# Two early steps multiplied in fp32, rounded products ahead of the waits for remainders, and the causal mask moved to GpSimd

**Trace summary.** One profiled execution on the slowest core, in us unless ns is written; L12 is line 12 of the kernel. 1 busy time (PEld: TensorE's weight loads), 2 busy tenths in 40 slices (PEclk: granted clock), 3 DMA queues, 4 the chain that ended last, 5 costly groups with the idle time before them and its releaser, 6 DMA issues.

```text
span 217.6 us, 4025 instructions; the slowest of 8 cores (216.2 to 217.6 us)
## 1 busy us (share of the span) xinstructions
PE 209.7 (96%) x1470; PEld 185.5 (85%) x1470; DVE 149.3 (69%) x370; ACT 111.3 (51%) x224; POOL 76.8 (35%) x66
## 2 busy tenths in 40 slices
PE   7989999999999999999999999988999999999995
PEld 2768999999999999999889997776776678888894
DVE  2558884665578877787567777879997766654342
ACT  2578876962262573454762351561899922332220
POOL 8235999988005223222302324220203003224220
PEclk9999999999999999999999999999999999999999
DMA  5999998000000000000001000000000000000000
GB/s 130 295 283 343 317 339 293 9 3 0 0 3 0 0 5 0 3 0 0 0 3 48 5 0 3 0 3 0 0 0 0 3 2 0 3 24 2 0 3 24
DMA packets 5492, 11.67 MB, mean 54 GB/s; under 512 B 736, under 2 KB 2144, under 8 KB 5472
## 3 DMA queue, kind: packets, MB, share of 16 engines
q1 hardware_dynamic: 5040, 11.14, 16.3%
q10 hardware_dynamic: 432, 0.26, 0.6%
HBM read 11.14 MB, written 0.26 MB: 52 GB/s over the span
## 4 chain that ended last, share of the span: by engine, by line
PE 77%; DVE 6%; DMA 5%; ACT 4%; issue 2%; SPq 2%; DVEq 1%; POOL 1%; ACTq 0%
PE acc L562 5%; PE acc L563 5%; PE acc L564 5%; PE g_ps L472 5%; PE g_ps L474 5%; PE g_ps L473 5%; DMA w_in<-in_w 5%; PE bank L453 3%; PE acc L497 2%; PE acc L499 2%; PE acc L498 2%; DVE bank L1003 2%; PE t_ps L453 2%; PE u_ps L472 2%; PE t_ps L474 2%
## 5 line engine op out<-in xcount | busy, mean ns | idle before, releaser
L1079 POOL TENSOR_TENSOR hid<-hid,spread 128x512 f32<-128x512 f32 x12 | 16.2, 1354 | 55.7 <-DVE hid L859 41.9
L1068 POOL TENSOR_TENSOR w_lo<-w_in,w_hi 128x768 fp32r<-128x768 f32 x17 | 32.2, 1917 | 8.8 <-ACT w_hi L704 8.8
L1087 POOL TENSOR_TENSOR hid<-hid,R 128x512 f32<-128x512 f32 x12 | 15.9, 1323 | 47.3 <-DVE hid L884 43.0
L562 PE MATMUL acc<-w_hi,h_hi 128*128 128x256 f32 x96 | 27.7, 288 | 0.0
L472 PE MATMUL g_ps<-xt_hi,w_hi 128*128 128x256 f32 x92 | 26.5, 288 | 0.9 <-ACT hid L725 0.7
L563 PE MATMUL acc<-w_lo,h_hi 128*128 128x256 f32 x96 | 27.1, 282 | 0.0
L564 PE MATMUL acc<-w_hi,h_lo 128*128 128x256 f32 x96 | 27.0, 281 | 0.0
L474 PE MATMUL g_ps<-xt_hi,w_lo 128*128 128x256 f32 x92 | 25.7, 280 | 0.0
L473 PE MATMUL g_ps<-xt_lo,w_hi 128*128 128x256 f32 x92 | 25.7, 279 | 0.0
L842 DVE TENSOR_TENSOR h_lo<-t_ps,h_hi 128x512 fp32r<-128x512 f32 x22 | 15.1, 688 | 10.0 <-ACT h_hi L704 9.7
L1003 DVE CUSTOM_DVE_ANT_0 bank<-bank,mask 128x256 f32<-128x256 f32 (+1 forms) x32 | 17.3, 578 | 4.5 <-PE bank L655 4.5
(11 more groups left out here) (181 smaller groups left out, 615.3 us busy)
## 6 DMA issues: line engine op xcount, KB each, us to landing
w_in<-in_w SPq DMA_DIRECT2D x23, 384.0 KB, 11.7
X<-in_x SPq DMA_DIRECT2D x3, 128.0 KB, 8.9
w_in<-in_w SPq DMA_DIRECT2D x3, 128.0 KB, 5.2
qkv_in<-in_qkv SPq DMA_DIRECT2D x1, 384.0 KB, 14.9
proj_in<-in_proj SPq DMA_DIRECT2D x1, 256.0 KB, 14.8
mask<-in_mask SPq DMA_DIRECT2D x1, 256.0 KB, 2.8
out_y<-X SPq DMA_DIRECT2D x2, 128.0 KB, 1.7
X<-in_x ACTq DMA_DIRECT2D x1, 128.0 KB, 2.8
```

The costliest lines, as they stand in the source:

```text
L562: nc.tensor.matmul(dst, mine_hi, hi, start=(k == 0 and a == 0), stop=False)
L1068: tt(w_lo[:, p, :], w_in[:, p, :], w_hi[:, p, :].bitcast(F32), ALU.subtract).then_inc(split_rest, 1)
L1079: tt(h, h, spread[1].unsqueeze(1).broadcast_to([P, PER, FT]), ALU.mult).then_inc(weighted, 1)
```

**Starting point.**

| What | Value |
|---|---|
| time, median of 3 runs | 220.53 us (220.08 to 220.91) |
| the profiled execution: its time, its span | 219.41 us, 217.6 us |
| TensorE busy | 209.7 us (96%), 1470 matmuls |
| VectorE busy | 149.3 us (69%) |
| ScalarE busy | 111.3 us (51%) |
| GpSimd busy | 76.8 us (35%) |
| share of the chain that ended last | PE 77%, DVE 6%, DMA 5%, ACT 4% |
| fp32r product with 256 columns, down of the first ffn, first of three | x96, mean 288 ns |
| GpSimd product over 128x512 (weigh) | x12, mean 1323 ns |
| ScalarE copy of 128x512 to fp32r | x22, mean 604 ns |
| load of one weight chunk, issue to landing | 384 KB, median 11.7 us |

**Computes.**

```python
x = x + 0.5 * ffn(layernorm(x))      # the same weights in both ffn
x = x + attn(layernorm(x))
x = x + 0.5 * ffn(layernorm(x))

def ffn(x):                          # E = 32 experts, TOP_K = 8, H = 256, I = 96
    probs = softmax(x @ gate_w.T)
    top_vals, top_idx = top_k(probs, 8)
    top_vals = top_vals / sum(top_vals)
    g = einsum('th,eih->eti', x, Wg)
    u = einsum('th,eih->eti', x, Wu)
    out = einsum('eti,ehi->eth', silu(g) * u, Wd)
    return einsum('te,eth->th', routing_matrix, out)   # every expert is computed

def attn(x):                         # 16 query heads, 4 key/value heads, head size 16, rope
    scores = q @ k.T / sqrt(16)      # masked causally
    return (softmax(scores) @ v) @ Wproj
```

**Modification.**

- Blocks 0 and 1 (not only 0) multiply weights and tokens in fp32 as landed in "G" and "U".
- Each group of three products does those of rounded token or hidden parts first, and waits for the remainder only then. "av" does its rounded product before it waits for the remainder.
- The causal mask of a diagonal block (key tile = query tile) is no longer added by a bf16 matmul into the scores. ScalarE writes one exponential, GpSimd sets the entries of later keys to 0 ("cap"), and ScalarE copies the result to the rounded part ("capped hi").
- GpSimd clears the buffers of attention after the first two "stats" and not before them.
- 13 products of zeros ("warm") in place of 18.
- The order lists of all four engines are new. The diff shows parts of them.

```diff
-EXACT = 1
+EXACT = 2
 PE_ORDER = [
...
-    ("part up",), ("warm", 17), ("part", 0), ("part", 1), ("U", 0), ("spread", 0), ("G", 0), ("G", 1), ("U", 1), ("U", 2), ("G", 2), ("D", 0),
+    ("warm", 9), ("warm", 10), ("warm", 11), ("turn", "1", 1), ("part", 0), ("warm", 12), ("logits", 0), ("part up",), ("part", 1), ("G", 0),
+    ("U", 0), ("spread", 0), ("U", 1), ("G", 1), ("U", 2), ("G", 2), ("D", 0), ("G", 3), ("U", 3), ("D", 1), ("G", 4), ("U", 4), ("D", 2), ("G", 5),
...
 ACT_ORDER = [
...
-    ("qt", 2, 0, 1), ("hidden", 1), ("e", 2, 0, 0), ("e", 2, 0, 1), ("e", 2, 0, 2), ("e", 2, 0, 3), ("e", 2, 1, 0), ("gate", 4), ("e", 2, 1, 1),
-    ("e", 2, 1, 2), ("e", 2, 1, 3), ("qt", 2, 1, 1), ("hidden", 2), ("e", 2, 2, 0), ("e", 2, 2, 1), ("gather", 2, 0), ("e", 2, 2, 2), ("e", 2, 2, 3),
-    ("e", 2, 3, 0), ("e", 2, 3, 1), ("e", 2, 3, 2), ("e", 2, 3, 3), ("hidden", 3), ("gather", 2, 1), ("turn", "y", 2), ("hidden", 4), ("gate", 5),
+    ("e", 2, 0, 2), ("hidden", 2), ("gate", 4), ("capped hi", 2, 0), ("e", 2, 0, 3), ("e", 2, 1, 0), ("e", 2, 1, 1), ("e", 2, 1, 2), ("qt", 2, 1, 1),
+    ("capped hi", 2, 1), ("e", 2, 1, 3), ("e", 2, 2, 0), ("e", 2, 2, 1), ("e", 2, 2, 2), ("gather", 2, 0), ("capped hi", 2, 2), ("e", 2, 2, 3),
+    ("e", 2, 3, 0), ("e", 2, 3, 1), ("e", 2, 3, 2), ("e", 2, 3, 3), ("capped hi", 2, 3), ("hidden", 3), ("gather", 2, 1), ("hidden", 4),
...
             def chunk(dst, k, part, cols, fresh):
+                if fresh:
+                    pe.wait_ge(split_hi, NTH["split hi", k])
                 for c in range(CK):
-                    hi, lo = w_hi[:, m, cols_of(part, c)], w_lo[:, m, cols_of(part, c)]
+                    hi = w_hi[:, k, cols_of(part, c)]
                     nc.tensor.matmul(dst, hi, xt_hi[:, c, cols], start=(c == 0), stop=False)
                     nc.tensor.matmul(dst, hi, xt_lo[:, c, cols], start=False, stop=False)
-                    end = nc.tensor.matmul(dst, lo, xt_hi[:, c, cols], start=False, stop=(c == CK - 1))
+                if fresh:
+                    pe.wait_ge(*is_split(k))
+                for c in range(CK):
+                    end = nc.tensor.matmul(dst, w_lo[:, k, cols_of(part, c)], xt_hi[:, c, cols], start=False, stop=(c == CK - 1))
...
                 elif name == "down":
-                    down(at[0], range(NS // 2, NS)).then_inc(down_done, 1)
+                    n, = at
+                    for q in range(NS // 2, NS):
+                        down(n, q, True)
+                    pe.wait_ge(h_lo_done, CH + n + 1)
+                    for q in range(NS):
+                        last = down(n, q, False)
+                    last.then_inc(down_done, 1)
...
                 elif name == "st":
                     last = nc.tensor.matmul(dst[:], kt[:, g % 2, g // 2, k * P:(k + 1) * P],
-                                            qt[half].rearrange("p r q -> p (r q)"), start=True, stop=(k != t))
-                    if k == t:
-
-                        pe.wait_ge(later_done, 1)
-                        last = nc.tensor.matmul(dst[:].rearrange("p (h q) -> p h q", h=HG), later_16[:],
-                                                ident_16[:].unsqueeze(1).broadcast_to([P, HG, P]), start=False, stop=True)
+                                            qt[half].rearrange("p r q -> p (r q)"), start=True, stop=True)
                     last.then_inc(full, 1)
...
                 elif name == "av":
-                    pe.wait_ge(*is_prob(at))
+                    pe.wait_ge(*is_rounded(at))
...
+                    nc.tensor.matmul(dst, v, p_hi, start=new, stop=False)
+                    pe.wait_ge(*is_prob(at))
+                    nc.tensor.matmul(dst, v, p_lo, start=False, stop=done).then_inc(av_done, 1)
...
                 elif name == "e":
-                    if at in IN_ONE:
+                    if k == t:
                         nc.scalar.activation(p, src[:], ACT.Exp, scale=SCALE, bias=bias).then_inc(free, 1)
...
+                elif name == "capped hi":
+                    t, g = at
+                    act.wait_ge(capped, NTH["cap", t, g])
+                    p_hi, p, _ = prob_of((t, g, t))
+                    copy(p_hi, p).then_inc(capped_hi, 1)
...
+                elif name == "cap":
+                    t, g = at
+                    pool.wait_ge(*is_taken(("st", t, g, t)))
+                    p = heads_of(prob_of((t, g, t))[1], HG)
+
+                    nc.gpsimd.affine_select(p, p, [[0, HG], [1, P]], ALU.is_ge, 0.0, base=0, channel_multiplier=-1).then_inc(capped, 1)
```

More of the change, by code:

```diff
@@ L108 @@
[L108 to L111, removed]
@@ L112 @@
-    ("hidden", 10), ("begin up", 11), ("up", 11), ("begin down", 9), ("down", 9), ("hidden", 11), ("begin down", 10), ("down", 10),
-    ("begin down", 11), ("down", 11),
+    ("warm", 0), ("warm", 1), ("warm", 2), ("warm", 3), ("warm", 4), ("warm", 5), ("warm", 6), ("warm", 7), ("warm", 8), ("turn", "1", 0),
+    ("warm", 9), ("warm", 10), ("warm", 11), ("turn", "1", 1), ("part", 0), ("warm", 12), ("logits", 0), ("part up",), ("part", 1), ("G", 0),
[11 rows of a table added]
+    ("begin gate", 0), ("logit", "2", 1), ("gate", 0), ("D", 22), ("D", 23), ("begin up", 0), ("up", 0), ("begin gate", 1), ("gate", 1),
@@ new lines @@
+    ("turn", "a", 2), ("hidden", 0), ("qkv", 2), ("begin down", 0), ("turn", "a", 3), ("begin gate", 2), ("gate", 2), ("qkv", 3), ("kt", 2),
[8 rows of a table added]
+    ("up", 4), ("av", 2, 3, 2), ("av", 2, 3, 3), ("down", 2), ("back", 2, 1), ("hidden", 4), ("begin down", 3), ("turn", "y", 2), ("begin up", 5),
+    ("proj", 2), ("down", 3), ("begin down", 4), ("down", 4), ("turn", "2", 2), ("up", 5), ("begin gate", 6), ("gate", 6), ("logit", "2", 2),
+    ("hidden", 5), ("begin up", 6), ("up", 6), ("begin down", 5), ("begin gate", 7), ("down", 5), ("gate", 7), ("hidden", 6), ("begin up", 7),
@@ new lines @@
+    ("up", 7), ("begin gate", 8), ("gate", 8), ("begin down", 6), ("begin up", 8), ("hidden", 7), ("up", 8), ("begin gate", 9), ("gate", 9),
+    ("down", 6), ("hidden", 8), ("begin up", 9), ("begin down", 7), ("up", 9), ("begin gate", 10), ("gate", 10), ("begin up", 10), ("up", 10),
+    ("down", 7), ("begin down", 8), ("hidden", 9), ("begin gate", 11), ("gate", 11), ("down", 8), ("hidden", 10), ("begin up", 11), ("up", 11),
+    ("begin down", 9), ("down", 9), ("hidden", 11), ("begin down", 10), ("down", 10), ("begin down", 11), ("down", 11),
@@ L131 @@
-    ("qsplit", 2, 0), ("qsplit", 2, 1), ("kt", 2), ("ksplit", 3), ("gate", 2), ("qt", 2, 0, 0), ("kt", 3), ("qt", 2, 1, 0), ("gate", 3),
[3 rows of a table removed]
-    ("turn", "2", 2), ("whole", "2", 2), ("gate", 6), ("top", "2", 2), ("hidden", 5), ("gate", 7), ("hidden", 6), ("gate", 8), ("hidden", 7),
-    ("gate", 9), ("hidden", 8), ("gate", 10), ("hidden", 9), ("gate", 11), ("hidden", 10), ("hidden", 11),
+    ("first hi", 0), ("whole", "1", 0), ("turn", "1", 0), ("first hi", 1), ("whole", "1", 1), ("first hi", 2), ("tops", 0), ("split hi", 1),
@@ new lines @@
+    ("table", "silu"), ("silu", 0), ("turn", "1", 1), ("spread", 0), ("split hi", 4), ("split hi", 5), ("split hi", 3), ("hi it", 0), ("silu", 1),
[5 rows of a table added]
+    ("table", "exp"), ("whole", "1", 3), ("tops", 1), ("hi it", 11), ("tanh", 12), ("spread", 1), ("tanh", 13), ("hi it", 12), ("turn", "a", 0),
+    ("tanh", 14), ("turn", "a", 1), ("qkv", 0), ("hi it", 13), ("ksplit", 0), ("qkv", 1), ("tanh", 15), ("kt", 0), ("qsplit", 1, 0), ("ksplit", 1),
[5 rows of a table added]
+    ("gate", 1), ("hidden", 0), ("qkv", 2), ("turn", "a", 3), ("ksplit", 2), ("qsplit", 2, 0), ("qsplit", 2, 1), ("qkv", 3), ("kt", 2), ("ksplit", 3),
[4 rows of a table added]
@@ L137 @@
+    ("turn", "y", 2), ("gate", 5), ("turn", "2", 2), ("whole", "2", 2), ("gate", 6), ("hidden", 5), ("top", "2", 2), ("gate", 7), ("hidden", 6),
+    ("gate", 8), ("hidden", 7), ("gate", 9), ("hidden", 8), ("gate", 10), ("hidden", 9), ("gate", 11), ("hidden", 10), ("hidden", 11),
 ]
 DVE_ORDER = [
-    ("stats", "1", 0), ("stats", "1", 1), ("norm", "1", 0), ("norm", "1", 1), ("turn", "1", 0), ("tops", 0), ("turn", "1", 1), ("route", 0),
[15 rows of a table removed]
-    ("top", "2", 1), ("weights", "2", 1), ("gated", 0), ("add", 1, 2), ("stats", "a", 2), ("add", 1, 3), ("stats", "a", 3), ("norm", "a", 2),
@@ L167 @@
+    ("weights", "2", 2), ("h lo", 5), ("up", 6), ("gated", 7), ("up", 7), ("h lo", 6), ("gated", 8), ("add", 2, 1), ("h lo", 7), ("up", 8),
+    ("gated", 9), ("up", 9), ("gated", 10), ("h lo", 8), ("h lo", 9), ("up", 10), ("gated", 11), ("h lo", 10), ("up", 11), ("h lo", 11),
+    ("add", 2, 2),
 ]
 POOL_ORDER = [
[4 rows of a table removed]
-    ("gate it", 18), ("gate it", 19), ("gate it", 20), ("gate it", 21), ("gate it", 22), ("stats", "2", 1), ("gate it", 23), ("weigh", 0),
-    ("stats", "a", 2), ("stats", "a", 3), ("weigh", 1), ("weigh", 2), ("weigh", 3), ("weigh", 4), ("stats", "2", 2), ("weigh", 5), ("weigh", 6),
@@ L176 @@
```

(129 more changed lines are left out.)

29 lines of the change are left out of this document (4 added, 25 removed), and 111 rows, old and new, of tables (ACT_ORDER, DVE_ORDER, PE_ORDER, POOL_ORDER).

**Predicted.** TensorE, busy 96% of the span, was taken to bound the kernel. The terms 0.9 + 0.5 + 0.6 + 0.5 - 0.6 came to 1.9 us gained, so 218.6 us, range 216.8 to 221.0 us.

**Effect.** New time over old: 0.9924, so faster.

The changed kernel took 218.58 us (median of 20 runs, 218.08 to 220.62), the kernel before 220.57 us beside it. The ratio is 0.9924, 95% interval 0.9906 to 0.9941: 1.7 us less, 1.3 to 2.1 (the two medians lie 2.0 us apart). All ratios leave out executions in which the cores of a die ran at a lower clock than the others; of the kernel with two fp32 blocks in the old orders that leaves two of seven, so it has no ratio.

The account below looks back on a forecast made before the run.

Parts of the forecast that it names:

- The mask: Attention's diagonal blocks: each of eight mask products taken off TensorE costs about 0.23 us, 1.9 us in all before discounts.
- the first four products: Mask products in the saturated first part, where TensorE has no idle time: a full gain, 0.9 us.
- the other four: Mask products where ScalarE is full, 5.00 us of 5: counted half, 0.5 us gained.
- the longer path of a diagonal block: Diagonal blocks pass through ScalarE, GpSimd and ScalarE again, with only three buffers for blocks: 0.6 us lost.
- Block 1 in fp32: First ffn: eight fp32 products, 1.8 us, replace 24 taking 2.8 us; of 1.0 us gained, about 0.6 reaches the end.
- The stop that the forecast set beside it: At 18.65 us TensorE stands for a remainder from GpSimd, so the next weights arrive no sooner.
- Other waits: Waits of two or three us in sum from 135 to 180 us shrink by some 0.5 us, rounded products starting first.
- Fewer zero products: Start of the kernel: fewer products of zeros on TensorE are worth nothing.

**Why the prediction was right in its sum, and where a step of it missed.**

**Main cause.** TensorE bounds this kernel, busy 96% of the span before and after, and the mask product was work on it that another engine could do. With the mask product put back alone the kernel took 219.68 us beside 219.44 us for the kernel before (ratio 1.0009), 1.9 us more than the changed kernel's ratio of 0.9924 gives: undoing this one part takes the whole gain. Beside it, the changed kernel with five more zero products and nothing else altered took 217.92 us, 1.8 us less. In the traces it is 1.4 us between the transposes of the second pair's routing weights (the end of the first half of the first ffn, near 66 us) and the last addition. The other parts sum to about nothing: 0.8 us gained behind those transposes by waiting for remainders late and by new orders, against 0.5 us and more lost ahead of them. The new orders by themselves, and the later clearing on GpSimd, were not run.

**The mask, forecast as 0.9 us gained on the first four products, 0.5 on the other four, and 0.6 us lost again to the longer path of a diagonal block.** Right in mechanism; the loss was priced too high. The forecast's terms for it come to 0.8 us net, and 1.4 us came. The two gains came as forecast: with the mask product back the stretch that holds the first four is 0.9 us longer, which is their whole price of 0.23 us each, and the stretch that holds the other four 0.5 us. The 0.6 us for the detour through GpSimd found no counterpart, unless it is the 0.4 us by which the second four fell short, which the forecast had already taken off for a full ScalarE. GpSimd's selection took 0.66 us (median), not the 1.3 us taken from its multiplication of the same size, and of the 3.6 us that ScalarE stood for it hardly any reached TensorE, whose idle time behind the routing transposes is 1.4 us, and 1.5 with the mask product back.

**Block 1 in fp32, forecast as 0.6 us gained.** This step missed, in its price and in its surroundings. The forecast read four matmul records in 1.03 us as four products of 0.22 us; the code makes two products there, and each fp32 product is two matmul instructions in the trace. So it costs 0.43 us, and block 1 in fp32 takes 3.5 us of TensorE where 24 fp32r products took 2.8 us: the forecast's 1.0 us saved is some 0.6 us added. The stop that the forecast set beside it, TensorE waiting near 18 us for GpSimd's remainder of a weight chunk, was read on the one core of eight that had it; in the changed kernel two cores stand 1.1 to 1.2 us there, and with 18 zero products six of eight stand 0.2 to 0.8 us. The front of the kernel came out later: the routing transposes of the second pair began at 67.0 us in place of 65.7, and at 66.2 to 66.3 us in kernels with at most one core at the lower clock level. The largest single loss there is a new wait. The remainders of chunks 2 and 3, the weights of block 1, still had to be made, VectorE and GpSimd were already busy 9.2 and 9.1 us of 10 between 20 and 30 us, and they hold each other up: VectorE's subtraction of 0.95 us took 2.39 us inside GpSimd's, and TensorE stood 1.15 us at 29 us for it. Moving that one subtraction ahead of a statistic of the layernorm took the wait away and brought the kernel to 216.93 us (ratio 0.9876), 1.1 us less than the changed kernel. With two blocks in fp32 in the orders of before, two executions took 222.09 and 222.86 us against 219.97, with a stop of 1.4 to 2.1 us for such a remainder, and on three of eight cores a granted clock of 0.50 from about 26 to 29 us behind it.

**Other waits, forecast as 0.5 us gained.** Undersized, in a way that cancelled the missed step. Waiting for remainders late alone, in the orders of before, gave ratio 0.9964, 0.8 us, with 0.3 us behind the routing transposes in its trace. In the whole change 0.8 us of the 2.2 us gained behind them are not the mask's, and TensorE's idle time there fell by as much, from 2.2 to 1.4 us; so about 0.5 us is left to late waits and new orders working together. They are not separable: with the waits put ahead again in the new orders the kernel took 226.55 us (ratio 1.0307), 8.4 us more.

**Fewer zero products, forecast as worth nothing.** Unsettled. In the changed kernel's trace TensorE stood 0.5 to 1.7 us behind its first nine zero products, and on five of eight cores it then still ran at half pace, up to about 10 us; with 14 in a row all eight were at full pace by about 8 us, and the routing transposes of the second pair came 0.8 us earlier, but the time (ratio 0.9933) can't be told from the changed kernel's.

**The sum.** Forecast 218.6 us, measured 218.58. The agreement is partly luck. Ahead of the second pair's routing transposes 0.6 us was to be gained and some 0.5 us was lost; behind them the terms come to 0.9 + 0.5 + 0.5 - 0.6 = 1.3 us, and 2.2 us came. The two errors, 1.1 and 0.9 us, cancel.

**What to carry to other kernels.**

When one engine is busy 96% of the span, take work off it even at the price of a longer path elsewhere, and price the removed work by the distance between starts: eight products of 0.23 us are 1.9 us, and 1.4 us came, whole where TensorE alone was full and about half where ScalarE was too. Before a price is read off a group of instructions, count how many of them the code makes one product of, and look at the other cores before a stop of one core is taken for the kernel's. And where work moves near the start, ask which engines feed the full one and whether they are full too; here VectorE and GpSimd were, and they held each other up. Late waits and the order of the work have to be judged together: the same edit was worth 0.8 us in one order and 8.4 us in the other.

**What the runs showed of the hardware.**

- A VectorE subtraction with both inputs in SBUF (128x768) took 0.95 us alone and 2.39 us when it began inside two GpSimd subtractions of the same form; where it stood ahead of the second of them, the two of GpSimd's took 4.55 us, and two alone take 3.7.
- The profile's granted clock read 1.00 while bf16 products of 512 columns started 0.43 us apart, twice the 0.21 us of other cores in the same stretch, in the first 10 us of the kernel. The distance between starts shows the level there, that column did not.
- With two blocks in fp32 in the orders of before, TensorE stood 1.4 to 2.1 us near 24 us. On the three cores where it had stood longest (2.0, 2.1 and 2.1 us) the granted clock read 0.50 from about 26 to 29 us, and fp32r products of 256 columns started 0.21 us apart in place of 0.12; on the other five it stayed at 1.00.
- GpSimd's selection over 128x512 took 0.66 us in place (median; 0.63 to 1.12), a multiplication of the same size 1.3 us.
- An fp32 product of 256 columns is two matmul instructions of 0.22 us, 0.43 us together; three fp32r products of the same size take 0.35 us. Multiplying in fp32 saves waiting for the rounding and the remainder ahead of it, not TensorE's time.
